# Graph attention: the softmax weights in a PSUM bank for VectorE's weighing, and three banks in place of four for the aggregation steps

### Which function is being tuned?

```python
h = (x @ W).reshape(n, heads, out_c)
s = jnp.einsum('nhc,hc->nh', h, a_src)
d = jnp.einsum('nhc,hc->nh', h, a_dst)
e = jax.nn.leaky_relu(s[src] + d[dst], NEG_SLOPE)
e_max = jax.ops.segment_max(e, dst, num_segments=n)
e = jnp.exp(e - e_max[dst])
denom = jax.ops.segment_sum(e, dst, num_segments=n)
alpha = e / (denom[dst] + 1e-16)
msg = h[src] * alpha[:, :, None]
out = jax.ops.segment_sum(msg, dst, num_segments=n)
```

### What does the change do?

ScalarE writes the exponentials of a batch twice: once into PSUM bank 3, for VectorE's weighing, and once into `R`, for the denominators. The first write waits until the batch before has been weighed whole (`scaled`). VectorE's `scale` reads the weights from bank 3. The steps rotate through banks 0 to 2, so that `step` k waits for `add_up` k-3 in place of k-4, and VectorE does `add_up` 4 ahead of `ratio` in place of behind it. The rotation applies to all four attention loops, the PSUM weights only to those with more than one head.

```diff
@@ -655,7 +655,7 @@
                 return v.tensor_tensor_scan(out_, d0, d1, init, o0, o1)
 
             tell("bank_free", TB)
-            tell("step_done", 4)
+            tell("step_done", 3)
             tell("moe_free", 4)
             L(v.memset(X[:, T - 1, :], 0.0))
             L(v.memset(zeros, 0.0))
@@ -949,13 +949,14 @@
                     if HEADS[g] == 1:
                         return
                     r = R[:, j, 2 * k:2 * k + 2, 0:c].rearrange("p u (h e) -> p u h e", h=H8)
-                    tt(r, r, R[:, j, 2 * k:2 * k + 2, c:c + 8].unsqueeze(3).to_broadcast((P, 2, H8, c // 8)),
+                    w = bank(3)[:, 2 * k * H8:(2 * k + 2) * H8].rearrange("p (u h) -> p u h", u=2)
+                    tt(r, r, w.unsqueeze(3).to_broadcast((P, 2, H8, c // 8)),
                        ALU.mult).then_inc(S("scaled"), 1)
 
                 def rescale(n, at0):
 
                     v.wait_ge(S("rho_ps"), n + (bb + 1))
-                    v.wait_ge(S("step_done"), n * S2 + (sb_ + 4))
+                    v.wait_ge(S("step_done"), n * S2 + (sb_ + 3))
                     f = bank(7)[:, P:P + H8]
                     a = R1[:, bass.ds(at0, c + 16)]
                     x, y = a[:, 0:c].rearrange("p (h e) -> p h e", h=H8), a[:, c:c + 8]
@@ -963,12 +964,12 @@
                                op0=ALU.add, op1=ALU.mult),
                            stt(out=y, in0=f, scalar=1.0, in1=y, op0=ALU.add, op1=ALU.mult)])
 
-                def add_up(n, k, at_):
+                def add_up(n, j, k, at_):
 
                     v.wait_ge(S("summed"), n * S2 + (sb_ + k + 1))
-                    v.wait_ge(S("step_done"), n * S2 + (sb_ + k + 4))
+                    v.wait_ge(S("step_done"), n * S2 + (sb_ + k + 3))
                     a = R1[:, bass.ds(at_, c + 16)]
-                    tt(a, a, bank(k % 4)[:, 0:c + 16], ALU.add).then_inc(S("step_done"), 1)
+                    tt(a, a, bank((j * S2 + k) % 3)[:, 0:c + 16], ALU.add).then_inc(S("step_done"), 1)
 
                 def period(q, j, count, more):
 
@@ -989,22 +990,23 @@
                     if more:
                         chain(n + 1)
                         edge_logits(j1)
-                    add_up(n, 0, offs[0])
-                    add_up(n, 1, offs[1])
+                    add_up(n, j, 0, offs[0])
+                    add_up(n, j, 1, offs[1])
                     if more:
                         edge_max(n + 1)
                     for k in range(4, min(count, 6)):
                         scale(n, j, k)
-                    add_up(n, 2, offs[2])
+                    add_up(n, j, 2, offs[2])
                     if more:
                         logits(n + 1, j1)
                     for k in range(6, count):
                         scale(n, j, k)
-                    add_up(n, 3, offs[3])
+                    for k in range(3, min(count, 5)):
+                        add_up(n, j, k, offs[k])
                     if more:
                         ratio(n + 1)
-                    for k in range(4, count):
-                        add_up(n, k, offs[k])
+                    for k in range(5, count):
+                        add_up(n, j, k, offs[k])
 
                 onehots(0, 0)
                 onehots(0, 1)
@@ -1024,7 +1026,7 @@
                 L.loop(whole, per, turn)
                 for n in range(whole * NB, es.batches):
                     period(n // NB, n % NB, S2 if n < es.batches - 1 else es.last, min(2, es.batches - 1 - n))
-                v.wait_ge(S("step_done"), es.steps + (sb_ + 4))
+                v.wait_ge(S("step_done"), es.steps + (sb_ + 3))
 
             def finish(g, es, c, told=None):
 
@@ -1403,6 +1405,10 @@
                 def weights_of(n, j):
 
                     s.wait_ge(S("z_ready"), n + (bb + 1))
+                    if HEADS[g] > 1:
+                        if not isinstance(n, int) or n or g:
+                            s.wait_ge(S("scaled"), n * S2 + sb_)
+                        act(bank(3)[:, 0:U * H8].rearrange("p (u h) -> p u h", u=U), ze[:, 0:U, :], ACT.Exp)
                     act(R[:, j, :, c:c + 8], ze[:, 0:U, :], ACT.Exp).then_inc(S("w_ready"), 1)
                     if not isinstance(n, int) or n or g:
                         s.wait_ge(S("rho_ready"), n + bb)
@@ -1716,7 +1722,7 @@
                     pe.wait_ge(S("scaled"), n * S2 + (sb_ + k + 1))
                     pe.wait_ge(S("step_done"), n * S2 + (sb_ + k + 1))
                     for u in (2 * k, 2 * k + 1):
-                        ins = mm(bank(k % 4)[:, 0:c + 16], oneh[:, u // G, u % G, :], R[:, j, u, 0:c + 16],
+                        ins = mm(bank((j * S2 + k) % 3)[:, 0:c + 16], oneh[:, u // G, u % G, :], R[:, j, u, 0:c + 16],
                                  start=(u % 2 == 0), stop=(u % 2 == 1))
                     ins.then_inc(S("summed"), 1)
 
```

### What does the profiler show before the change?

The page is one execution under the profiler, slowest core; times in us unless marked ns, Lnnn a source line. Parts: engine busy times, 40 slices in busy tenths (PEclk is TensorE's granted clock), DMA queues, the critical chain, the costliest instruction groups (busy, mean ns, idle before and its releaser), DMA issues.

```text
span 3724.9 us, 44424 instructions
## 1 busy us (share of the span) xinstructions
PE 2373.4 (64%) x11309; PEld 1744.9 (47%) x11310; DVE 2002.0 (54%) x5074; ACT 855.0 (23%) x2215; POOL 1645.2 (44%) x1673
## 2 busy tenths in 40 slices
PE   1277477777546777773266659998547777653394
PEld 0146344455334555553155547786434555442262
DVE  6523567777734555456344452224857777686332
ACT  0042111112124555551011213222111111110020
POOL 0000677777227777750377730000077777720202
PEclk9699688877767888885555559999777788876555
DMA  1301344444124444430211120000144444412133
GB/s 48 124 0 54 97 132 126 130 126 125 45 91 129 135 135 129 134 89 5 44 33 38 32 62 12 0 0 0 55 113 124 125 131 125 134 32 47 52 101 108
DMA packets 148527, 300.01 MB, mean 81 GB/s; under 512 B 35350, under 2 KB 90185, under 8 KB 148195
## 3 DMA queue, kind: packets, MB, share of 16 engines
q0 software_dynamic: 75360, 188.47, 19.1%
q1 hardware_dynamic: 73092, 110.63, 9.8%
HBM read 266.54 MB, written 32.44 MB: 80 GB/s over the span
## 4 chain that ended last, share of the span: by engine, by line
POOL 31%; PE 31%; DVE 15%; issue 14%; DMA 6%; ACT 2%; SPq 1%; DVEq 0%; POOLq 0%; ACTq 0%; PEldq 0%
POOL arena L607 30%; PE PS L1719 7%; PE PS L1826 5%; PE PS L1836 5%; PE PS L1647 4%; DMA arena<-tab,idx 3%; PE PS L1581 2%; PE PS L1914 2%; DVE keys L692 2%; PE PS L1908 2%; PE PS L1779 1%; DVE st L816 1%; POOL xs L633 1%; POOL arena L641 1%; PE PS L1612 1%
## 5 line engine op out<-in xcount | busy, mean ns | idle before, releaser
L607 POOL DMA_INDIRECT arena<-tab,idx x1608 | 1590.0, 989 | 1691.7 <-issue 853.8
L1719 PE MATMUL PS<-arena,oneh 128*128 128x272 f32 (+1 forms) x3216 | 1052.9, 490 | 217.4 <-DVE arena L952 140.9
L1719 PEld LDWEIGHTS PS<-arena,oneh 128*128 128x128 f32 x3216 | 750.4, 261 | 455.1 <-DVE arena L952 201.0
L971 DVE TENSOR_TENSOR arena<-arena,PS 128x272 f32 (+1 forms) x804 | 314.7, 391 | 189.9 <-PE PS L1719 94.3
L952 DVE TENSOR_TENSOR arena<-arena 128x512 f32<-128x512 f32 (+1 forms) x584 | 306.9, 567 | 28.7 <-DVE MB L655 9.8
L655 DVE TENSOR_TENSOR_SCAN MA<-flN,sS 128x128 f32<-128x128 bf16 x102 | 43.6, 428 | 467.6 <-ACT sS L1348 467.6
L1348 ACT ACTIVATE oneh<-PS 128x1024 f32<-128x1024 bf16 x204 | 209.0, 1024 | 369.9 <-PE PS L1666 363.5
L1581 PE MATMUL PS<-ident,arena 128*128 128x128 f32 (+4 forms) x447 | 92.6, 361 | 282.6 <-DVEq L652 130.3
L1581 PEld LDWEIGHTS PS<-ident,arena 128*128 128x128 f32 (+4 forms) x447 | 74.6, 190 | 308.7 <-issue 137.4
L1666 PE MATMUL PS<-identB,onehT 128*128 128x128 bf16 x1632 | 146.3, 242 | 75.1 <-issue 53.7
L1581 PE MATMUL PS<-ident,sE 128*128 128x128 f32 x102 | 39.1, 384 | 232.4 <-ACT sE L1348 232.4
(11 more groups left out here) (324 smaller groups left out, 3089.7 us busy)
## 6 DMA issues: line engine op xcount, KB each, us to landing
onehT<-rel_rows_m SPq DMA_DIRECT2D x84, 512.0 KB, 4.1
arena<-tab,idx POOLq DMA_INDIRECT x1608
tab<-arena SPq DMA_DIRECT2D x3, 3300.0 KB, 11.7
onehT<-rel_rows_f SPq DMA_DIRECT2D x18, 512.0 KB, 3.8
xs<-arena SPq DMA_DIRECT2D x1, 7168.0 KB, 23.6
arena<-xs SPq DMA_DIRECT2D x14, 512.0 KB, 3.9
ys<-arena SPq DMA_DIRECT2D x14, 512.0 KB, 2.9
arena<-in_L_ffn_W SPq DMA_DIRECT2D x3, 2048.0 KB, 11.1
```

What stands on the lines that cost most here:

```text
L607: pool.indirect_dma_start(out=R[:, j, u, 0:c + 8], out_offset=None, in_=tab[g], in_offset=bass.IndirectOffsetOnAxis(ap=idx[:, j, u:u + 1], ...
L971: tt(a, a, bank(k % 4)[:, 0:c + 16], ALU.add).then_inc(S("step_done"), 1)
L1719: ins = mm(bank(k % 4)[:, 0:c + 16], oneh[:, u // G, u % G, :], R[:, j, u, 0:c + 16], start=(u % 2 == 0), stop=(u % 2 == 1))
```

### How fast was the old version?

| | before |
|---|---|
| time, median of 3 | 3724.74 us (3720.2 to 3733.71) |
| the profiled execution's own time | 3727.68 us |
| its span | 3724.9 us |
| mean granted TensorE clock | 0.752 of full speed |
| PE busy | 2373.4 us (64%) |
| VectorE (DVE) busy | 2002.0 us (54%) |
| GpSimd (POOL) busy | 1645.2 us (44%) |
| ScalarE (ACT) busy | 855.0 us (23%) |

### What happened to the run time?

Slower: a run takes 1.6% more time than it did.

| | before | after |
|---|---|---|
| time, median of 4 | 3729.22 us (3720.2 to 3735.51) | 3787.01 us (3783.71 to 3791.9) |
| ratio to before, 95% interval | | 1.0156 (1.0132 to 1.0179) |
| profiled execution, its span | 3724.9 us | 3781.2 us |
| mean granted TensorE clock | 0.752 | 0.749 |
| first gather start to last gather end, loop 1 (8 heads) | 575.9 us | 595.4 us |

The change made the kernel slower by 58 us. The four loop rows are read from GpSimd's timeline. Of the 56.3 us between the two spans, 19.5 + 14.2 = 33.7 lie in the two 8-head loops, 16.3 in the 1-head loop, -2.9 in the 4-head loop, and 9.2 outside the gathers, most of it where the batches behind a loop's last gather drain (3.2 us between loops 1 and 2, 2.7 behind each of loops 3 and 4).

The account below looks back on a forecast made before the run. GpSimd's gathers were taken to set the pace until computing used up 0.86 us a batch; 1.0 to 2.0 us added less that left about 0.6 us a batch, 34 us over two 8-head loops: 3755 us, range 3695 to 3800.

Parts of the forecast that it names:

- The direction: Whole kernel: slower by over 0.5% with chance 0.48, within 0.5% 0.25, faster by over 0.5% 0.27.
- the 1-head loop "about unchanged": Attention loop with one head: time about unchanged, since it weighs on ScalarE and its VectorE work is short.
- The 4-head loop, also given as unchanged: Attention loop with four heads: time about unchanged, since its steps are small.
- The lost bank in the 8-head loops: 8-head loops: step 3 waits for addition 0, step 6 for addition 3; 1.0 to 2.0 us a batch added, 0.86 absorbed.
- TensorE's idle time ahead of the scores: First loop, 500 to 900 us: TensorE waits 16.3 us in 19 batches, 0.86 us each, all the room computing has.
- The weighing, counted as 0.3 us a batch cheaper: VectorE's weighing in the graph-attention loops: some 0.3 us a batch cheaper.
- The gathers' gain: First loop's gathers: weighing out of SBUF's way gives back about 11 us in 400, some 0.6 us a batch.
- The strongest way to the other side: Additions come early enough, GpSimd still sets the pace and gains 0.6 us in 56 batches: 3692 us.

### Why was the prediction wrong in size, and where it was right?

Terms: a batch of 16 gathers is summed by TensorE in 8 steps, 0 to 7, each into a PSUM bank; VectorE's addition k takes step k's sums out of the bank and so frees it. The carries are the running maxima that pass from one group of edges to the next.

The main cause of the slowdown is one wait that the loss of the fourth bank makes: TensorE's step 3 must wait until VectorE has done addition 0, which stands behind the chain of small operations on the next batch's row ends, and the carries and the row maximum of that batch stand behind step 3. With addition 0 alone moved ahead of the row maximum, into time in which VectorE waited anyway, the changed kernel fell from 3787.0 to 3704.5 us. The granted clock is not the cause: in the 1-head loop it was 0.84 before and after, between 1200 and 1600 us.

- **The direction.** The prediction said slower with a chance of 0.48 and named 3755 us; it came out at 3787.0, from 3729.2. The range to 3800 held it, but the size was 58 us where 30 had been forecast.
- **The step that failed: the 1-head loop "about unchanged".** The reason given was that ScalarE does its weighing and VectorE has little to do there. But VectorE's amount of work isn't what step 3 waits for: addition 0 stands behind the same chain of row ends, carries and small operations, some 3 us from the end of the row-end matmuls to the end of the addition in the 8-head and in the 1-head loop, while the rows of step 3 are ready early. Step 3 waited 1.56 us a batch, and the loop grew from 559.6 to 575.9 us: 16.3 us that the sum lacked. The wait is the cause: with addition 0 moved it was gone and the loop took 560.6 us. Its size is less certain, as the loop took 568.4 us in a kernel with the same code there and 580.4 us in one with only additions 2 and 3 moved. The 4-head loop, also given as unchanged, was: 365.0 and 362.1 us.
- **A term that was left out.** Behind the last gather of a loop no gather hides the computing. The time from there to the loop's last step grew by 8.2 us over the four loops, most of the 9.2 us by which the rest of the span outside the gathers grew.
- **The lost bank in the 8-head loops: the sum right, in part by luck.** The prediction gave step 3 a wait of 1.2 us and step 6 one of 1.1 us a batch, 1.0 to 2.0 us in effect, of which 0.86 us would be absorbed by TensorE's idle time ahead of the scores, 34 us in sum. Measured: 1.79 to 2.09 us and 0.66 to 0.77 us, and 33.7 us in the two loops; the idle time ahead of the scores was indeed used up (16.3 to 1.0 us in a stretch of 400). The parts were off: step 3's wait was sized too low and step 6's too high. The weighing, counted as 0.3 us a batch cheaper with its weights in PSUM, became 0.05 us cheaper (8 times 689 to 683 ns). And the shorter gathers counted even while computing set the pace: with three banks and the weights left in SBUF the two loops lost 58.5 us. Nor are the two waits of equal weight. With additions 2 and 3 moved ahead, so that step 6 no longer waited for one, the kernel took 3774.3 us; with addition 0 alone moved, 3704.5 us.
- **The gathers' gain.** The step was that VectorE's weighing with both inputs in SBUF stretches GpSimd's gathers, and that the weights in PSUM give back 0.035 us of a gather's 1.01. Measured: 0.041 us, from 1.009 to 0.968. Right in kind and nearly in size. For the case in which the gathers set the pace, 0.6 us in each of 56 batches had been given, 34 us; with the additions moved out of the way the weights in PSUM were worth 25 us (3724.9 to 3699.8; 23 us by the ratios to the kernel before). The Trainium skill ("SBUF — State Buffer", section "Who interferes with whom") says that a VectorE instruction with two SBUF inputs contends with a GpSimd instruction that reads SBUF, and one with at most one SBUF input outside the two-port modes does not. The traces agree: a gather took 1.011 us in the one and 0.962 us in the other of the two kernels that differ in the weights' place alone.
- **The strongest way to the other side** was that GpSimd goes on setting the pace, at 3692 us. It did not happen in this order of work, but with additions 0, 2 and 3 moved ahead the kernel took 3699.8 us, 0.9924 of before (0.991 to 0.9938). The mechanism was real, the condition for it (additions early enough) was not met.
- **The rest of what came with the weights in PSUM** cost nothing that could be measured: with four banks, the weights read from SBUF and the exponential late and doubled, the kernel took 3727.3 us, 0.9999 of before (0.9987 to 1.0012). And three banks with the weights left in SBUF took 3807.0 us: without its useful half the change would have been worse by 20 us.
- Why a bank had to go for the weights: the kernel's other banks are each written by TensorE during the weighing, and the Trainium skill ("PSUM — Partial Sum Buffer", section "PSUM bank collisions raise a hardware error") says that two engines that are at once on the same 32 partitions of one bank raise an error, whatever columns they touch. No run here shows it; weights in the spare columns of a used bank were not tried.

### What carries over to other kernels?

When a rotation of buffers gets shorter, find for each producer step the release that it now waits for, and read what stands between that release and its own inputs in the releasing engine's fixed order: here it was a chain of short dependent operations and not a load of work, and it cost some 9 to 21 us even in the loop where the releasing engine had no weighing to do. The cure can be an order and not a buffer: here one release, put where its engine waits anyway, let three banks do the work of four. A gain (a faster gather) that arrives together with a new wait is best judged by undoing each alone.

### What did the runs show of the hardware that was not expected?

The last expert stage ran at two granted clocks with the same work. In the profiled execution of the kernel with addition 0 moved ahead (three banks, weights in PSUM) it was faster than in all other traces. Windows behind the last gather (length; busy time and count for PE, PEld, DVE, ACT, POOL; then granted clock, DMA share, GB/s), of that execution:

```profile
3450.00:3500.00 50.00, 1.23 (x6) 0.72 (x4) 11.32 (x19) 0.62 (x2) 26.08 (x25) 0.56 0.23 79
3500.00:3550.00 50.00, 49.66 (x267) 33.52 (x268) 25.35 (x66) 19.00 (x66) 0.00 (x0) 0.96 0.54 164
```

of the kernel with additions 2 and 3 moved as well:

```profile
3450.00:3500.00 50.00, 1.99 (x5) 0.97 (x4) 11.32 (x19) 0.62 (x2) 26.00 (x25) 0.53 0.22 74
3500.00:3550.00 50.00, 49.04 (x152) 31.46 (x153) 15.43 (x37) 10.69 (x38) 0.00 (x0) 0.50 0.31 96
```

and of the kernel before:

```profile
3550.00:3650.00 100.00, 100.00 (x305) 64.00 (x306) 31.80 (x76) 22.09 (x77) 0.00 (x0) 0.50 0.31 100
```

TensorE was busy nearly all the time in each of them, and it had stood almost idle (1.2 and 2.0 us of 50) ahead of the stage in the first two; yet one then ran at a granted clock of 0.96, near 2.4 GHz, with 267 matmuls in 50 us, and the others at 0.50, 1.2 GHz, with 152. The expert matmuls took 714 and 433 ns before, and 431 and 291 ns in the fast execution. From last gather to end it was 372.1 us there, 438.7 before and 439.9 with all three additions moved. The three timed executions of the same kernel were 67 to 69 us longer than the fast one, so the program alone does not decide the clock; what does stayed open. It is larger than the whole effect of the change, and differences of totals mean something only where the executions agree on it.
